# First stage of an attention and convolution kernel: dense two-row probabilities, 64-row output tiles, one float32r block, keys by values in column tiles

**Profiler page.** The page is one execution under the profiler, slowest core; times in us unless marked ns, Lnnn a source line. Parts: engine busy times, 40 slices in busy tenths (PEclk is TensorE's granted clock), DMA queues, the critical chain, the costliest instruction groups (busy, mean ns, idle before and its releaser), DMA issues. The chain is left out here.

```text
span 1316.8 us, 30215 instructions
## 1 busy us (share of the span) xinstructions
PE 1262.5 (96%) x9569; PEld 1040.9 (79%) x9569; DVE 1057.4 (80%) x1953; ACT 715.0 (54%) x1355; POOL 539.1 (41%) x431
## 2 busy tenths in 40 slices
PE   5999999999999849999999999999999889999998
PEld 4989999999999737888888888888888765555554
DVE  6877888878878637899999999999999657777776
ACT  4656666666666425665556656655656433333332
POOL 4333333333333235554555454455444233333331
PEclk9999999999999969999999999999999989999999
DMA  2587878768799589999977787777986247667773
GB/s 92 154 229 221 244 222 262 230 203 257 222 260 302 173 262 273 260 255 259 262 235 235 240 249 237 247 241 236 257 259 183 66 154 205 207 201 212 206 204 114
DMA packets 221650, 290.72 MB, mean 221 GB/s; under 512 B 15952, under 2 KB 165968, under 8 KB 209328
## 3 DMA queue, kind: packets, MB, share of 16 engines
q1 hardware_dynamic: 221616, 290.29, 74.8%
HBM read 188.80 MB, written 119.54 MB: 234 GB/s over the span
## 5 line engine op out<-in xcount | busy, mean ns | idle before, releaser
L774 POOL TENSOR_TENSOR rim<-halo,consts 64x512 f32<-64x512 f32 x192 | 270.3, 1408 | 286.7 <-PE ps_dw L817 230.4
L816 PE MATMUL ps_dw<-own,taps 128*128 128x256 f32 x768 | 232.3, 384 | 23.4 <-POOL rim L774 20.4
L902 ACT COPY own<-raw_stage 128x512 f32<-128x512 f32 x192 | 214.1, 1135 | 41.2 <-DMA raw_stage<-raw_qkv 24.6
L817 PE MATMUL ps_dw<-rim,taps 128*128 128x256 f32 x768 | 230.3, 382 | 0.0
L960 DVE COPY rim<-raw_stage 32x448 f32<-32x448 f32 x192 | 190.6, 993 | 17.0 <-DMA raw_stage<-raw_qkv 11.2
L817 PEld LDWEIGHTS ps_dw<-rim,taps 128*128 128x128 f32 x768 | 147.1, 192 | 20.4
L816 PEld LDWEIGHTS ps_dw<-own,taps 128*128 128x128 f32 x768 | 132.5, 192 | 37.4 <-issue 24.0
L526 POOL TENSOR_TENSOR x_lo<-x_in,x_hi 128x512 fp32r<-128x512 f32 x64 | 81.5, 1274 | 170.3 <-ACT x_hi L477 170.3
L962 DVE COPY rim<-raw_stage 32x448 f32<-32x448 f32 x192 | 132.5, 690 | 2.6
L535 POOL TENSOR_TENSOR x_lo<-x,x_hi 128x512 fp32r<-128x512 f32 x64 | 82.3, 1285 | 109.7 <-ACT x_hi L505 109.7
L1167 PE MATMUL ps_p<-q_over_den,fold 128*128 128x512 f32 x256 | 126.7, 618 | 0.0
(11 more groups left out here) (139 smaller groups left out, 2693.4 us busy)
## 6 DMA issues: line engine op xcount, KB each, us to landing
taps<-in_taps SPq DMA_DIRECT2D x48, 1024.0 KB, 8.7
raw_stage<-raw_qkv SPq DMA_DIRECT2D x48, 1024.0 KB, 7.6
raw_qkv<-raw_stage SPq DMA_DIRECT2D x15, 3072.0 KB, 12.4
halo<-side_pixels SPq DMA_DIRECT2D x92, 191.2 KB
x_in<-in_x SPq DMA_DIRECT2D x64, 256.0 KB, 3.6
x_steps<-x SPq DMA_DIRECT2D x64, 256.0 KB, 3.5
q_aggregated<-raw_stage SPq DMA_DIRECT2D x16, 1024.0 KB, 6.3
raw_stage<-q_aggregated SPq DMA_DIRECT2D x64, 256.0 KB, 3.8
```

The costliest lines, as they stand in the source:

```text
L774: pool.tensor_tensor(dst, src, inside, ALU.mult).then_inc(side_done, 1)
L816: pe.matmul(ps_dw[k % 2][:, c, :], taps[s][:, 0, 2 * k + c, :], own[k][:, c, :], start=True, stop=False)
L817: mm = pe.matmul(ps_dw[k % 2][:, c, :], taps[s][:, 1, 2 * k + c, :], rim[k][:, c, :], start=False, stop=True)
L902: act.copy(own[k][:], raw[s][:, :, 2 * k:2 * k + 2].rearrange("p t c -> p c t")).then_inc(own_done, 1)
```

**Old kernel.**

| what | value |
|---|---|
| time, median of three runs | 1319.0 us (1318.2 to 1319.97) |
| profiled execution, its own time | 1318.64 us |
| span of the profiled execution | 1316.8 us |
| TensorE matmul busy | 1262.5 us (96%) |
| VectorE busy | 1057.4 us (80%) |
| ScalarE busy | 715.0 us (54%) |
| GpSimd busy | 539.1 us (41%) |
| TensorE clock granted, 100 to 200 us | 1.00 of full speed |

**Computes.**

```python
# first layer, on a = x
q = einsum('bchw,oc->bhwo', a, wq) + bq        # likewise k, v
attn = softmax(einsum('bhqc,bhkc->bhqk', q, k) / sqrt(128))   # 64 x 64 for each row h
x1 = a + einsum('bhqk,bhkc->bhqc', attn, v).transpose(0, 3, 1, 2) * Wp
# second layer
qkv = einsum('oc,bchw->bohw', w_qkv, x1)
ms = concat([qkv, pointwise(depthwise_5x5(qkv))])    # 16 + 16 heads of dimension 8
kv = einsum('bhnd,bhne->bhde', relu(k), [v, 1])
out = x1 + batch_norm(w_proj @ (relu(q) @ kv / denominator))
```

**Modification.** Probabilities of two image rows lie side by side in one 128 x 64 tile (rows 4i+odd and 4i+2+odd on the upper and lower partitions), two transposes of 128 x 128 serve a step instead of four, and the output is computed in eight matmuls with 64 rows of keys and 64 columns of queries, into two PSUM banks. y and the values share a bank. The keys by values of each quadrant of 32 key channels are multiplied with the 32 matching value channels and two columns of ones, in four column tiles. On TensorE y and the first half of the projection now stand next to each other, behind the second half of the previous slot. VectorE and ScalarE get a new order of work. Left out below are the constants `ROW_QUADS` = 2, `KV_TILES` = 4 and `KVT` = 34.

```diff
@@ -290,15 +291,16 @@
         v_tok = sb("v_tok", [P, 2, STEP_TILES, C])
         row_max, row_sum, row_inv = (sb(n, [P, STEP_TILES]) for n in ("row_max", "row_sum", "row_inv"))
         shifted = sb("shifted", [P, STEP_TILES, W])
-        probs = sb("probs", [P, 2, STEP_TILES, P])
-        probs_t = sb("probs_t", [P, STEP_TILES, P])
-        k1, v1 = sb("k1", [P, 2, STEP_TILES, C]), sb("v1", [P, 2, STEP_TILES, KV])
+        probs = sb("probs", [P, 2, STEP_TILES, W])
+        probs_t = sb("probs_t", [P, ROW_QUADS, P])
+        k1, v1 = sb("k1", [P, 2, STEP_TILES, C]), sb("v1", [P, 2, STEP_TILES, KV_TILES, KVT])
         stage = keep["stage"]
         kv1 = keep["kv1"]
-        ps_y, ps_v = bank("ps_y", [P, STEP]), bank("ps_v", [P, STEP_TILES, C])
+        ps_yv = bank("ps_yv", [P, STEP])
+        ps_y, ps_v = ps_yv, ps_yv[:].rearrange("p (t c) -> p t c", c=C)
         ps_s = bank("ps_s", [P, STEP_TILES, 2 * W])
         exps = ps_s[:, :, W:2 * W]
-        ps_pt, ps_o = bank("ps_pt", [P, STEP_TILES, P]), bank("ps_o", [P, STEP])
+        ps_pt, ps_o = bank("ps_pt", [P, ROW_QUADS, P]), bank("ps_o", [P, 2, 512])
         ps_qkv = [bank(f"ps_qkv{i}", [P, 512]) for i in range(2)]
         ps_kv = bank("ps_kv", [P, 512])
 
@@ -390,45 +392,49 @@
 
                     pe.wait_ge(x_lo_done, a + 1)
                     if past(a, 1):
-                        pe.wait_ge(y_out, a)
+                        pe.wait_ge(v_out, a)
                     pe.matmul(ps_y[:], keep["wqk_hi"][:], x_hi[:, j % 2, :], start=True, stop=False)
                     pe.matmul(ps_y[:], keep["wqk_lo"][:], x_hi[:, j % 2, :], start=False, stop=False)
                     pe.matmul(ps_y[:], keep["wqk_hi"][:], x_lo[:, j % 2, :], start=False, stop=True).then_inc(y_mm, 1)
-                    pe.wait_ge(x_loaded[j], 16 * (it + 1))
-                    if past(a, 1):
-                        pe.wait_ge(v_out, a)
-                    for t in range(STEP_TILES):
-                        mm = pe.matmul(ps_v[:, t, :], x_in[:, j, t * P:(t + 1) * P], keep["wv_t"][:], start=True, stop=True)
-                    mm.then_inc(v_mm, 1)
+                if within(ic, SETS):
+                    pe.wait_ge(x1_lo_done, c + 1)
+                    project(c, jc, 0)
                 if within(ib, SETS):
                     pe.wait_ge(probs_done, b + 1)
                     if past(b, 1):
                         pe.wait_ge(pt_out, b)
+                    for i in range(ROW_QUADS):
+                        mm = pe.transpose(ps_pt[:, i, :], probs[:, jb % 2, 2 * i:2 * i + 2, :].rearrange("p a k -> p (a k)"), ident)
+                    mm.then_inc(pt_mm, 1)
+                if within(it, SETS):
+                    pe.wait_ge(x_loaded[j], 16 * (it + 1))
+                    pe.wait_ge(y_out, a + 1)
                     for t in range(STEP_TILES):
-                        mm = pe.transpose(ps_pt[:, t, :], probs[:, jb % 2, t, :], ident)
-                    mm.then_inc(pt_mm, 1)
-                if within(ic, SETS):
-                    pe.wait_ge(x1_lo_done, c + 1)
-                    project(c, jc, 0)
-                if within(it, SETS):
-                    pe.wait_ge(y_out, a + 1)
-                    if past(a, 1):
-                        pe.wait_ge(probs_done, a)
-
-                    for t in range(STEP_TILES):
-                        for r in range(ROWS):
-                            at = t * P + r * W
-                            mm = pe.matmul(ps_s[r * W:(r + 1) * W, t, 0:W], y[:, j % 2, at:at + W],
-                                           x_in[:, j, at:at + W], start=True, stop=True)
-                    mm.then_inc(s_mm, 1)
+                        mm = pe.matmul(ps_v[:, t, :], x_in[:, j, t * P:(t + 1) * P], keep["wv_t"][:], start=True, stop=True)
+                    mm.then_inc(v_mm, 1)
                 if within(ib, SETS):
                     pe.wait_ge(pt_out, b + 1)
                     pe.wait_ge(v_out, b + 1)
                     if past(b, 1):
                         pe.wait_ge(x1_done, b)
                     for t in range(STEP_TILES):
-                        mm = pe.matmul(ps_o[:, t * P:(t + 1) * P], v_tok[:, jb % 2, t, :], probs_t[:, t, :], start=True, stop=True)
+                        i, half = t // 2, t % 2
+                        for odd in range(2):
+                            keys = slice(odd * W, (odd + 1) * W)
+                            mm = pe.matmul(ps_o[:, odd, t * W:(t + 1) * W], v_tok[keys, jb % 2, t, :],
+                                           probs_t[keys, i, half * W:(half + 1) * W], start=True, stop=True)
                     mm.then_inc(o_mm, 1)
+                if within(it, SETS):
+                    if past(a, 1):
+                        pe.wait_ge(probs_done, a)
+
+                    for i in range(ROW_QUADS):
+                        for odd in range(2):
+                            for half in range(2):
+                                at = (4 * i + 2 * half + odd) * W
+                                mm = pe.matmul(ps_s[half * W:(half + 1) * W, 2 * i + odd, 0:W], y[:, j % 2, at:at + W],
+                                               x_in[:, j, at:at + W], start=True, stop=True)
+                    mm.then_inc(s_mm, 1)
                 if within(ik, SETS):
 
                     pe.wait_ge(even_out, 2 * c)
@@ -436,8 +442,10 @@
                     if jk == 0 and past(ik, 1):
                         pe.wait_ge(kv_out, ik)
                     for t in range(STEP_TILES):
-                        mm = pe.matmul(ps_kv[:, 0:KV], k1[:, jk % 2, t, :], v1[:, jk % 2, t, :],
-                                       start=jk == 0 and t == 0, stop=jk == UNROLL - 1 and t == STEP_TILES - 1)
+                        for i in range(KV_TILES):
+                            rows = slice(i * QUADRANT, (i + 1) * QUADRANT)
+                            mm = pe.matmul(ps_kv[rows, 0:KVT], k1[:, jk % 2, t, rows], v1[:, jk % 2, t, i, :],
+                                           start=jk == 0 and t == 0, stop=jk == UNROLL - 1 and t == STEP_TILES - 1)
                     mm.then_inc(kv_mm, 1)
                 if within(ic, SETS):
                     project(c, jc, 2)
@@ -462,7 +470,7 @@
             copy(stage[:, bass.ds(at, STAGE)].rearrange("p (g t d) -> p g t d", g=GROUPS, d=D)[:, :, STEP_TILES * jc + t, :],
                  src[:, 0:QKV].rearrange("p (g d) -> p g d", d=D))
             relu(k1[:, jc % 2, t, :], src[:, C:2 * C])
-            copy(v1[:, jc % 2, t, 0:C], src[:, 2 * C:3 * C]).then_inc(done, 1)
+            copy(v1[:, jc % 2, t, :, 0:QUADRANT], src[:, 2 * C:3 * C].rearrange("p (i e) -> p i e", e=QUADRANT)).then_inc(done, 1)
 
         @block.scalar
         def _(act):
@@ -485,6 +493,8 @@
                     if past(a, 2):
                         act.wait_ge(s_mm, a - 1)
                     act.activation(y[:, j % 2, :], ps_y[:], ACT.Identity, bias=keep["key_bias"][:, 0:1]).then_inc(y_out, 1)
+                if within(ic, SETS):
+                    tile_out(act, act.copy, relu, c, ic, jc, 0, even_out)
                 if within(ib, SETS):
                     act.wait_ge(pt_mm, b + 1)
                     if past(b, 1):
@@ -492,17 +502,15 @@
                     act.copy(probs_t[:], ps_pt[:]).then_inc(pt_out, 1)
                 if within(ia, SETS):
                     x_upper(ia, ja)
-                if within(ic, SETS):
-                    tile_out(act, act.copy, relu, c, ic, jc, 0, even_out)
+                if within(ib, SETS):
+                    act.wait_ge(x1_done, b + 1)
+                    if past(b, 2):
+
+                        act.wait_ge(qkv_mm, STEP_TILES * (b - 1))
+                    act.copy(tiled(x1_hi[:, jb % 2, :]), by_patch(x1[:, jb, :])).then_inc(x1_hi_done, 1)
                 if within(it, SETS):
                     act.wait_ge(shift_done, a + 1)
                     act.activation(exps, shifted[:], ACT.Exp, scale=SCALE).then_inc(exp_done, 1)
-                if within(ib, SETS):
-                    act.wait_ge(x1_done, b + 1)
-                    if past(b, 2):
-
-                        act.wait_ge(qkv_mm, STEP_TILES * (b - 1))
-                    act.copy(tiled(x1_hi[:, jb % 2, :]), by_patch(x1[:, jb, :])).then_inc(x1_hi_done, 1)
                 if within(ic, SETS):
                     tile_out(act, act.copy, relu, c, ic, jc, 2, even_out)
 
@@ -553,13 +561,24 @@
                 a = UNROLL * it + j
                 (ib, jb), (ic, jc), (ik, jk) = (back(it, j, lag, UNROLL) for lag in (1, 2, 3))
                 b, c = a - 1, a - 2
+                if within(ic, SETS):
+                    tile_out(dve, dve.tensor_copy, relu, c, ic, jc, 1, odd_out)
                 if within(it, SETS):
                     dve.wait_ge(v_mm, a + 1)
                     if past(a, 2):
                         dve.wait_ge(o_mm, a - 1)
-                    dve.tensor_copy(v_tok[:, j % 2], ps_v[:]).then_inc(v_out, 1)
-                if within(ic, SETS):
```

(64 more changed lines are left out.)

**Forecast.** The prediction took TensorE to bound the 64-step first stage; savings of 0.17, 0.25 and 0.1 us against costs of 0.19 and 0.1 gave 0.23 us a step, 15 us over 64 steps, hence 1304 us, range 1286 to 1322.

**After the run.** New time over old: 1.0117, so slower.

| what | after |
|---|---|
| time, median of four runs | 1333.0 us (1332.1 to 1334.0); the kernel before on the same chip 1318.6 us |
| ratio to the kernel before | 1.0117, 95% interval 1.0099 to 1.0136: 1.2% slower |
| profiled execution, its own time and span | 1332.11 us, 1330.3 us |
| TensorE, VectorE, ScalarE busy | 1257.6 us (95%), 1040.7 us (78%), 703.2 us (53%) |

The account below looks back on a forecast made before the run.

Parts of the forecast that it names:

- saving on TensorE of 0.23 us a step: First stage, 64 steps: sum of the savings and costs forecast on TensorE, 15 us over the stage.
- What bounds the stage: First stage: TensorE, busy 99.91 of 100 us against VectorE's 80.60, sets the time; a step takes about 6.75 us.
- the exception: First stage: TensorE's saving counts unless the new order of work makes TensorE wait; no size given.
- VectorE's loop: First stage: estimated near 5.9 us a step, below TensorE's 6.5, so it should not bind, though little is left.
- The keys by values: TensorE, each step: 32 instructions at 25 to 38 ns, 0.8 to 1.2 us, taken as 1.0, costing 0.19 us.
- The output: TensorE, each step: 16 instructions at 38 to 62 ns, 0.6 to 1.0 us, taken as 0.75, saving 0.25 us.
- The transposes: TensorE, each step: two transposes instead of four save about 0.17 us of 0.35.
- Changes of tile shape: TensorE, each step: more changes of tile shape cost about 0.1 us.
- Placing y next to the projection: TensorE, each step: one return to float32r work fewer saves about 0.1 us.
- The named way to the other side: Keys by values cost 0.41 us more, output saves nothing, step grows 0.2 us, to 1332 us; chance of slower 0.21.

**Why the prediction was wrong.**

The forecast was 1304 us, from a saving on TensorE of 0.23 us a step; the kernel took 1333.0 us. Point by point:

- **What bounds the stage.** The prediction took TensorE, busy 99.91 of 100 us, as what bounds the stage, so that its saving counts unless the new order makes it wait. The reading of the profile before was right, and the exception is what happened: TensorE fell to 96.07 us of 100.
- **The step that failed: VectorE's loop was put "near 5.9 us, below TensorE's 6.5, so it should not bind".** The estimate gave no terms; it named VectorE's work, its wait for the exponential and the last tile that the early projection needs. The loop that closed also holds TensorE's own work ahead of the output: it runs transposes, values, output, addition, maximum, shift, exponential, sum, reciprocal, evacuation of the last projected tile, second half of the early projection, and back to the transposes. Once round it measured 6.78, 6.97, 6.95 and 7.05 us in four steps in turn, the longest with the masked keys by values in it, and the steps took 6.80 to 7.02 us against 6.73 before. A loop through three engines bound although TensorE was 96% busy, VectorE 76% and ScalarE 58%.
- **Main cause of the measured outcome: the order of work, not the tiles.** The new order with the old tiles took 1346.5 us against 1320.1 beside it (steps of 7.16 us); the new tiles in the old order took 1320.5. With the tiles kept and y still next to the first half of the projection, but the scores moved back ahead of the output and the maximum ahead of the addition (the values behind the output, the exponential ahead of the high part, y and the values in two banks), it took 1312.6 against 1320.6 (steps of 6.54 us). The banks are not the cause: the kernel with the new order and the old tiles also had two. In the old order VectorE worked on the scores while TensorE formed the output, and ScalarE's exponential ran beside the addition; in the new one all of it is in a line.
- **Sizes on TensorE.** The keys by values were taken at 1.0 us and measured 0.39: the price was 25 to 38 ns for each instruction, the upper end from the scores, and the 32 small instructions took 12 ns each. The output was taken at 0.75 us and measured 1.04: half the rows and half the columns in twice the instructions saved nothing. The transposes saved 0.13 us of the 0.17 forecast. Changes of tile shape were to cost 0.1 us: the values, now ahead of the 64-row output, took 0.99 instead of 0.89. Placing y next to the projection was to save 0.1 us: the six early products took 1.14 us instead of 1.23 where nothing held them, but with their waits 1.40 in the median, and they started 0.43 us late. Without waits the work fell by about 0.5 us a step, twice the forecast, and none of it reached the time; the largest part of it, the keys by values, is not in the loop.
- **The named way to the other side** had the right time, 1332 us, by luck, for a reason that did not happen: the keys by values were to cost 0.41 us more a step, and cost 0.42 us less.
- **Where TensorE's saving goes without the new order.** A second limit, which the prediction didn't see, lay just under the old step of 6.73 us. With the keys by values alone the kernel took 1319.4 us against 1320.1, with all new tiles in the old order 1320.5: ordinary steps fell to 6.42 and about 6.2 us, but once in four steps ScalarE waited up to 3 or 4 us for a load of x that was issued behind the 3 MB store. Splitting that store in two, in neighbouring steps, brought the tiles in the old order to 1288.7 us against 1320.6. The sign was in the waits of the kernel before (100 to 400 us; total, times, longest):

```profile
ACT x_hi L477 <- DMA x_in<-in_x: 15.5, 11, 2.3
```

Part of that already showed: the first step of seven of the sixteen sets took 7.0 to 8.5 us instead of 6.73, 4.8 us in all.

Open stays how the two branches of the loop, over the low part and over VectorE, share the wait in each of the four steps, why the addition starts up to 0.19 us later in two of them, and how much of the 4.4 us in the first four steps is order and how much is the bank that y and the values share (the first values wait 0.87 us for ScalarE's y there). With the old tiles, the new order and two banks the first four steps took 27.2 us, against 27.3 after the change and 22.9 before, so the order alone can cost that much.

**What to carry to other kernels.**

Before changing an order in a software pipeline, follow one item round the whole loop, through every engine, until the first instruction comes again, and add the durations and signals; a sum near the period binds, though every engine has room. Keep independent chains (scores to probabilities, output to next input) side by side: start first the one that is longer on other engines. When the bounding engine gets faster, look for waits that cost little now and come once in several steps, such as a small load issued behind a large store; splitting the store was worth 32 us here on top of the new tiles in the old order. It was not tried with the old tiles.

**What the runs showed of the hardware.**

- Column tiles of 32, which here also cut the columns from 130 to 34, pay even for tiny fp32 matmuls. 32 instructions of 128 rows, 32 weights and 34 columns took 0.39 us from the first start to the start of what follows, 12 ns each; the eight larger ones before took 0.81 us. The output ahead of them took 1.09 us instead of 1.00 with nothing else changed. The Trainium skill, "TensorEngine Tiling (Array Packing)", section Performance Considerations, gives each matmul about 60 cycles of overhead; at the 2.4 GHz level that would be an estimated 25 ns each, 0.8 us for the 32 instructions of the profile and 0.4 us for the 16 matmuls of the program. The trace's 0.39 us is half of the first and agrees with the second.
- Row tiles of 64 did not pay. Sixteen instructions with 64 rows, 128 weights and 64 columns took 1.04 us against 1.00 for eight with 128 rows and 128 columns. The same section of the Trainium skill recommends two row tiles for a contraction of 64; nothing of a gain is seen in this trace. The loads of weights of 64 x 128 still take 187 ns on average, against 191 for 128 x 128; that they are what sets the pace is a guess.
- A stall of a microsecond or more can cost more than itself. In the kernel with the new tiles in the old order TensorE stood still 1.31 us before 260.67 us, and its float32r products then started 0.32 us apart instead of 0.17. Its timeline (start, duration, instruction, idle time before it and what ended it), and the busy times of those 4 us (PE, PEld, DVE, ACT, POOL, then the granted clock, 0.59):

```profile
260.67 0.69 PE L383 MATMUL ps_qkv<-wqkv_hi,x_hi 128*128 128x384 f32 x1 [1.31 <-ACT v L476]
261.15 0.52 PE L384 MATMUL ps_qkv<-wqkv_lo,x_hi 128*128 128x384 f32 x1
261.47 0.52 PE L385 MATMUL ps_qkv<-wqkv_hi,x_lo 128*128 128x384 f32 x1
```

```profile
260.00:264.00 4.00, 3.33 (x9) 3.08 (x10) 2.08 (x7) 2.25 (x8) 2.52 (x2) 0.59 0.91 280
```

The clock stood at 1.00 in the 4 us before, fell to the 1.2 GHz level for most of this stretch, and was back at 0.99 in the 4 us after it. Behind six of the eleven stalls of over 0.5 us between 100 and 400 us the mean granted clock of a stretch of 4 us fell to 0.57 to 0.75. Behind the other five, the longest of them 2.85 us before 289.82 us, it did not. So some of the stalls cost their own length and some slow matmuls behind it; what decides which is open.
